# Sixteen quantised weight units turned by DMA transposes in SBUF instead of by TensorE and a ScalarE copy

**Trace summary.** The page is one execution under the profiler, slowest core; times in us unless marked ns, Lnnn a source line. Parts: engine busy times, 40 slices in busy tenths (PEclk is TensorE's granted clock), DMA queues, the critical chain, the costliest instruction groups (busy, mean ns, idle before and its releaser), DMA issues.

```text
span 1453.9 us, 24801 instructions; the slowest of 8 cores (1442.6 to 1453.9 us)
## 1 busy us (share of the span) xinstructions
PE 1278.6 (88%) x8592; PEld 832.5 (57%) x8592; DVE 1018.8 (70%) x1422; ACT 691.7 (48%) x1309; POOL 52.5 (4%) x91
## 2 busy tenths in 40 slices
PE   1869888988354588999999999999999999999997
PEld 1435545554132276576576685775765766757753
DVE  6478768677688526767767767667677677676757
ACT  6545646424355366264363463552644635536511
POOL 2400101000000000000000000000000000000000
PEclk9989999998555788999999999999999999999999
DMA  8976564685576291021221211212212112112121
GB/s 184 212 208 211 166 183 179 156 217 169 186 272 217 92 311 45 30 88 38 80 67 42 96 44 59 87 52 66 87 33 86 62 45 96 47 59 88 33 91 59
DMA packets 49177, 165.22 MB, mean 114 GB/s; under 512 B 6429, under 2 KB 8542, under 8 KB 44958
## 3 DMA queue, kind: packets, MB, share of 16 engines
q1 hardware_dynamic: 37358, 136.11, 28.6%
q0 software_dynamic: 11696, 27.53, 8.8%
HBM read 132.94 MB, written 42.21 MB: 120 GB/s over the span
## 4 chain that ended last, share of the span: by engine, by line
PE 70%; DVE 9%; DMA 9%; DVEq 5%; issue 3%; ACT 2%; SPq 0%; POOL 0%; another core or an unknown queue 0%; ACTq 0%; POOLq 0%
PE psA L935 30%; PE psB L953 29%; DMA gow<-gwT 3%; DMA hg_s<-Hg 3%; PE psA L787 2%; PE psB L816 2%; DVE wq L1064 1%; DVEq L1275 1%; DMA xa_t<-x 1%; PE psA L816 1%; PE psA L645 1%; PE psA L964 1%; DVEq L1318 1%; DVEq L1051 1%; DMA wst<-wpjP 1%
## 5 line engine op out<-in xcount | busy, mean ns | idle before, releaser
L935 PE MATMUL psA<-xqT_t,WfcT 128*128 128x256 bf16 x4096 | 461.0, 275 | 7.8 <-ACT xqT_t L1545 5.0
L935 PEld LDWEIGHTS psA<-xqT_t,WfcT 128*128 128x128 bf16 x4096 | 403.7, 99 | 67.2 <-issue 8.5
L953 PE MATMUL psB<-WpjT,hq_t 128*128 128x512 bf16 x1920 | 421.6, 379 | 0.0
L953 PEld LDWEIGHTS psB<-WpjT,hq_t 128*128 128x128 bf16 x1920 | 186.7, 98 | 216.7
L1555 ACT ACTIVATE h_t<-psA,bfc_t 128x256 f32<-128x256 f32 x512 | 215.2, 474 | 195.1 <-PE psA L935 189.1
L1112 DVE TENSOR_TENSOR acc_t<-acc_t,ab_t 128x512 bf16<-128x512 bf16 x224 | 95.3, 425 | 149.3 <-ACT ab_t L1566 140.8
L1134 DVE TENSOR_TENSOR hq_t<-h_t,rsb_t 128x2048 int16<-128x2048 f32 x64 | 146.4, 2288 | 62.7 <-PE psB L953 60.3
L1566 ACT ACTIVATE ab_t<-h_t 128x512 bf16<-128x512 f32 x256 | 161.0, 635 | 5.4 <-DVE acc_t L1112 5.4
L1571 ACT ACTIVATE xa_t<-xa_t,nmr_t,rstd_t 128x1024 f32<-128x1024 f32 x32 | 39.7, 1240 | 127.4 <-DMA xa_t<-x 127.4
L1545 ACT CAST xqT_t<-psA 128x512 bf16<-128x512 f32 x56 | 30.1, 589 | 122.8 <-PE psA L915 122.8
L1138 DVE TENSOR_TENSOR hq_t<-hq_t,scb_t 128x2048 bf16<-128x2048 int16 x64 | 78.4, 1225 | 6.2 <-issue 0.4
(11 more groups left out here) (169 smaller groups left out, 1331.5 us busy)
## 6 DMA issues: line engine op xcount, KB each, us to landing
xt<-x SPq DMA_DIRECT2D x32, 512.0 KB, 7.2
wst<-wfcP SPq DMA_DIRECT2D x16, 1024.0 KB, 9.8
wst<-wpjP SPq DMA_DIRECT2D x16, 1024.0 KB, 6.6
xa_t<-x SPq DMA_DIRECT2D x32, 512.0 KB, 3.5
x_t<-x SPq DMA_DIRECT2D x30, 512.0 KB, 3.5
out<-x_t SPq DMA_DIRECT2D x30, 512.0 KB, 2.6
wfc_s<-wq SPq DMA_DIRECT2D x16, 512.0 KB, 7.8
wpj_s<-wq SPq DMA_DIRECT2D x16, 512.0 KB, 6.1
```

The costliest lines, as they stand in the source:

```text
L935: last = e.matmul(psA.ap()[:, 512 * (q % 4) + TT * r: 512 * (q % 4) + TT * r + TT], WfcT.ap()[:, 1024 * t + 128 * s:1024 * t + 128 * s + 128],
L953: last = e.matmul(bankB(2 * a + nh), hq_t.ap()[:, TT * t + 128 * a:TT * t + 128 * a + 128], wp4[:, 8 * nh:8 * nh + 8, t, :], start=(t == 0 ...
```

**Starting point.**

- time, median of 3 runs: 1456.7 us (1452.51 to 1504.59)
- the profiled execution's own time: 1455.47 us
- its span, slowest core (3): 1453.9 us; cores 1442.6 to 1453.9 us
- mean granted TensorE clock of core 3: 0.937
- busy over the span: PE, PEld, DVE, ACT, POOL: 88%, 57%, 70%, 48%, 4%
- DMA: 165.22 MB, mean 114 GB/s

**Computes.**

```python
xn = _layernorm(x)
# s: chunks of 64 tokens, rfft over the chunk, 33 frequencies
#   the 4 lowest: block causal attention (q, k, v, o projections), mixed with alpha
#   the 29 others: depthwise causal conv (7 taps), gelu, 1024x1024 product, times
#                  g = sigmoid(mean(chunk) @ gate_w.T), plus the input; irfft
# ffn:
def block_quant(v, m_bits, bk):              # m_bits = 3, bk = 32, along K
    vb = v.reshape(*lead, K // bk, bk)
    amax = max(abs(vb), axis=-1)
    scale = exp2(floor(log2(amax)) - m_bits)
    return (round(vb / scale) * scale).reshape(v.shape)
def lowprec_linear(x, w, b, m_bits, bk):
    return einsum('bsk,nk->bsn', block_quant(x), block_quant(w)) + b
h = gelu(lowprec_linear(xn, w_fc, b_fc))     # w_fc (4096, 1024)
ffn = lowprec_linear(h, w_proj, b_proj)      # w_proj (1024, 4096)
out = x + s * silu(ffn)
```

**Modification.** Each of the 16 units is turned by one DMA with `transpose=True` from `wq` into `wab`, seen as 16 blocks of 128x128, issued on SyncE's queue (`turn_wu`), and stored from `wab`. `wab` is free in this stage (`act_wab` uses it from unit 16 on, and waits for the last store). `pe_wtr`, `act_wev` and the waits on them are gone; VectorE waits for the transpose of unit n - 2, not for its store, before it writes `wq` again. On SyncE, the transpose of unit m waits for the store of unit m - 1, and the store of unit m for its transpose.

```diff
--- before.py
+++ after.py
@@ -179,8 +179,7 @@
     wp_ld = sem("wp_ld")
     v_wfree = sem("v_wfree")
     v_wq = sem("v_wq")
-    t_wtr = sem("t_wtr")
-    s_wev = sem("s_wev")
+    wt_tr = sem("wt_tr")
     xa_ld = sem("xa_ld")
     v_xfree = sem("v_xfree")
     v_xq = sem("v_xq")
@@ -412,24 +411,16 @@
         load_wu(e, 0)
         e.wait_ge(gw_ld, 16)
         load_wu(e, 1)
-        for g in range(4):
-            m = 4 * g
+        for m in range(16):
+            n = 8 * (m // 4) + 2 * (m % 4) + 12
             load_wu(e, m + 2)
-            load_xt(e, 8 * g + 12)
-            load_xt(e, 8 * g + 13)
+            if m % 4:
+                turn_wu(e, m)
+            load_xt(e, n)
+            load_xt(e, n + 1)
+            if m % 4 == 0:
+                turn_wu(e, m)
             store_wu(e, m)
-            load_xt(e, 8 * g + 14)
-            load_xt(e, 8 * g + 15)
-            load_wu(e, m + 3)
-            store_wu(e, m + 1)
-            load_xt(e, 8 * g + 16)
-            load_xt(e, 8 * g + 17)
-            load_wu(e, m + 4)
-            store_wu(e, m + 2)
-            load_xt(e, 8 * g + 18)
-            load_xt(e, 8 * g + 19)
-            load_wu(e, m + 5)
-            store_wu(e, m + 3)
         for n in range(16, 20):
             load_wu(e, n + 2)
             store_wu(e, n)
@@ -530,13 +521,21 @@
             e.wait_ge(v_wfree, n - 1)
         e.dma_start(out=wstage(n), in_=wsrc(SEQ[n])).then_inc(wst_ld[n % 2], 16)
 
+    def turn_wu(e, n):
+        e.wait_ge(v_wq, n + 1)
+        if n >= 1:
+            e.wait_ge(wq_st[(n - 1) % 2], 16 * ((n - 1) // 2 + 1))
+        e.dma_start(out=wab.ap().rearrange("p (z k) -> p z k", k=128), in_=wqs(n),
+                    transpose=True).then_inc(wt_tr, 16)
+
     def store_wu(e, n):
         u = SEQ[n]
         if u >= 16:
-            e.wait_ge(s_wev, u - 15)
+            e.wait_ge(wt_tr, 16 * (n + 1))
+            e.dma_start(out=wdst(u), in_=wab.ap()).then_inc(wq_st[n % 2], 16)
         else:
             e.wait_ge(v_wq, n + 1)
-        e.dma_start(out=wdst(u), in_=wqs(n)).then_inc(wq_st[n % 2], 16)
+            e.dma_start(out=wdst(u), in_=wqs(n)).then_inc(wq_st[n % 2], 16)
 
     def load_x(e, n):
         if n == 0:
@@ -633,7 +632,6 @@
 
     def pe_qkv(e):
         e.wait_ge(s_ev, NSUB)
-        e.wait_ge(s_wev, 16)
         e.wait_ge(s_conv, 64)
         e.wait_ge(s_gbc, 16)
         e.wait_ge(v_h, 32)
@@ -667,8 +665,6 @@
         e.wait_ge(v_gm, g + 1)
         if g >= 1:
             e.wait_ge(v_h, 8 * g)
-        if g == 0:
-            e.wait_ge(s_wev, 1)
         for hf in range(2):
             for k in range(8):
                 last = e.matmul(bankB(hf)[0:64, :], GmT.ap()[:, 64 * k:64 * k + 64],
@@ -777,8 +773,6 @@
                 e.wait_ge(s_dw, dblk - 3)
         if z == 0:
             e.wait_ge(s_ev, 8 * g + 8)
-            if g >= 1:
-                e.wait_ge(s_wev, 4 * g)
         L = NL[comp]
         src = (cp_r if comp == 0 else cp_i)[g % 2].ap().rearrange(
             "p (k c l) -> p k c l", k=8, l=L)[:, dblk, :, :]
@@ -807,7 +801,6 @@
         e.wait_ge(pwr_ld if comp == 0 else pwi_ld, 16)
         if k % 4 == 0 and comp == 1:
             e.wait_ge(s_gate, k // 4 + 1)
-            e.wait_ge(s_wev, k + 1)
         if k >= 1:
             e.wait_ge(v_h, 2 * k - 1 + comp)
         for hf in range(2):
@@ -848,8 +841,6 @@
                 pe_conv(e, g, z)
                 if z == 8 and g >= 1:
                     pe_gate(e, g)
-                if z == 12:
-                    pe_wtr(e, 4 * g)
             for q in range(4):
                 k = 4 * g + q
                 n = 8 * g + 8 + 2 * q
@@ -862,17 +853,11 @@
                     pe_pw(e, k, 0)
                 if g < 3:
                     pe_dft(e, n)
-                if q == 3:
-                    pe_wtr(e, 4 * g + 3)
-                    if g < 3:
-                        pe_dft(e, n + 1)
+                if q == 3 and g < 3:
+                    pe_dft(e, n + 1)
                 pe_pw(e, k, 1)
                 if q < 3 and g < 3:
                     pe_dft(e, n + 1)
-                if q < 2:
-                    if q == 0:
-                        e.wait_ge(s_conv, 16 * g + 16)
-                    pe_wtr(e, 4 * g + 1 + q)
 
         pe_qkv(e)
         pe_scores(e, 0)
@@ -885,21 +870,6 @@
         pe_oproj(e)
         pe_xtr(e, 1)
         pe_ffn(e)
-
-
-    def wtr_ps(m):
-        return (psB if m % 4 == 0 else psA).ap().bitcast(BF16)[:, 0:2048]
-
-    def pe_wtr(e, m):
-        e.wait_ge(v_wq, m + 1)
-        if m >= 1:
-            e.wait_ge(s_wev, m)
-        if m % 4 == 0 and m >= 4:
-            e.wait_ge(s_gate, m // 4 + 1)
-        for z in range(16):
-            last = e.transpose(wtr_ps(m)[:, 128 * z:128 * z + 128],
-                               wqs(m)[:, 128 * z:128 * z + 128], I128b.ap())
-        last.then_inc(t_wtr, 1)
 
 
     def xtr_ps(n):
@@ -1060,7 +1030,10 @@
             e.tensor_scalar(wr16.bitcast(I16), wa16.ap().bitcast(I16), -1.0, RS_KH,
                             op0=AluOpType.mult, op1=AluOpType.add)
             e.drain()
-            e.wait_ge(wq_st[n % 2], 16 * (n // 2))
+            if n < 18:
+                e.wait_ge(wt_tr, 16 * (n - 1))
+            else:
+                e.wait_ge(wq_st[n % 2], 16 * (n // 2))
             e.tensor_tensor(dsti, src, wr16.unsqueeze(1).broadcast_to([128, 32, 64]),
                             op=AluOpType.mult).then_inc(v_wfree, 1)
         elif part == 1:
@@ -1509,10 +1482,6 @@
         src = bankA(n % 2)[:, 0:16 * LR].rearrange("p (c l) -> p c l", l=LR)[:, :, 0:L]
         e.activation(dst, src, AF.Gelu).then_inc(s_conv, 1)
 
-    def act_wev(e, m):
-        e.wait_ge(t_wtr, m + 1)
-        e.copy(wqs(m), wtr_ps(m)).then_inc(s_wev, 1)
-
     def act_gbc(e, k):
         e.wait_ge(t_gbc, k + 1)
         if k >= 1:
@@ -1526,6 +1495,8 @@
             e.wait_ge(v_wab, n - 17)
         if n == 17:
             e.wait_ge(v_ghl, 4)
+        if n == 16:
+            e.wait_ge(wq_st[1], 16 * 8)
         e.activation(wabs(n), wstage(n), AF.Abs, scale=ABS_SC).then_inc(s_wab, 1)
 
 
@@ -1634,8 +1605,6 @@
                     act_xnb(e, 8 * g + 9)
                 if z == 9 and g >= 1:
                     act_gate(e, g)
-                if z == 13:
-                    act_wev(e, 4 * g)
             if g == 0:
                 act_gate(e, 0)
             for q in range(4):
@@ -1646,14 +1615,10 @@
                     act_ev(e, n)
                     if q < 3:
                         act_xnb(e, n + 2)
-                if q == 3:
-                    act_wev(e, 4 * g + 3)
                 if g < 3:
                     act_ev(e, n + 1)
                     if q < 3:
                         act_xnb(e, n + 3)
-                if q < 2:
-                    act_wev(e, 4 * g + 1 + q)
         act_wab(e, 16)
         act_wab(e, 17)
         for i in range(8):
```

**Predicted.** In the mixer stage no engine was full, TensorE nearest its limit, transfers next; added transposes would fill the DMA engines and serialise the queue. Plus 45 us, minus 15 for TensorE, gives plus 30: 1487 us, between 1438 and 1570.

**Outcome.** New time over old: 1.0067, so slower.

The changed kernel takes 1467.7 us (median of 8 runs) against 1457.1 us before: 1.0067 of before, 95% interval 1.0040 to 1.0093, so about 10 us slower. The profiled execution took 1464.4 us, its slowest core (core 2) spans 1462.8 us.

The account below looks back on a forecast made before the run.

Parts of the forecast that it names:

- The direction: Whole kernel: slower, 1487 us; chances: slower by over 2% 0.53, within 2% 0.37, faster by over 2% 0.10.
- the mechanism that it gave most weight: Mixer stage, 63 to 335 us: sixteen transposes add 96 us to 180 us of DMA work, so other transfers come late.
- The price of a transpose: Mixer stage: each 512 KB DMA transpose takes about 6 us of the DMA engines, 16 x 6 = 96 us.
- the bulk rate: Opposite case, mixer: transposes at 1.5 us each, 24 us, fit the transfers' slack; kernel about 1440 us; no separate chance given.
- Full engines: Mixer stage: DMA work of 276 us against 272; full bursts run over; weights, x tiles and Hg stores come late.
- The serial chain: SyncE's queue, single buffer wab: transpose, store, next transpose take 18 us a unit against 17; with crowding, 45 us.
- nothing after 335 us is touched: After the mixer stage: no work changes there, and the stage's delay passes on whole to the kernel's end.
- TensorE's relief: Mixer stage: TensorE loses 56 us of transposes; at most 15 us of that shows in the end.

**Why the prediction was wrong.**

The forecast was 1487 us, 30 us slower; measured were 1467.7 us, about 10 us slower. The direction was right. The sum was three times too large, and the mechanism that it gave most weight was not the one that costs.

- **The main cause of the measured outcome.** Each DMA transpose is a link in a chain on SyncE's one queue: transpose, store from the single buffer `wab`, next transpose, with the weight loads behind them. Where its transposes land in time the chain costs next to nothing (1451.0 us, below). It breaks at the last four of the 16 units, because the transpose of unit 12 lands beside two 2 MB weight loads of GpSimd and takes 30.3 us instead of 5 to 9. The string of four then ends at 338 us, where ScalarE waits 21 us for the buffer, VectorE 16 us and TensorE 11 us behind it. With another buffer for ScalarE's next results and the second of these loads (that of the o projection) moved behind the transposes, the same chain gave 1451.0 us, 0.9977 of before; with another buffer alone, 1.0040. The move by itself did not make the kernel before faster (1.0036).
- **The price of a transpose was too high.** The forecast took 6 us of all DMA engines for each, between 1.5 us at the bulk rate and 15 us in pieces of 256 B at the fixed cost of the packets seen before. They are pieces of 256 B (33,280 more packets under 512 B, where 16 x 2,048 is 32,768), yet each transpose costs 4.2 us of all engines: SyncE's queue took 62.9% of 275 us, before 38.6%, and the difference over 16 is that. So a packet of 256 B takes about 0.033 us of an engine, not 0.12; the fixed cost read from large packets did not carry over. The Trainium skill, page "Advanced Engine Details and Errata", section "X-Bar Transpose (TRN2)", says that DMA transposes on this chip are as fast as regular DMAs. The trace doesn't agree: 4.2 us against the 1.5 us that 512 KB take at the queue's rate before (2.9 us a MB), nearly three times as much.
- **Full engines were taken for a late end.** The forecast added 96 us to 180 us of DMA work in a stage of 272 us and let bursts run over. The share did rise from 66% to 90%, but the sum stayed below the stage (180 and 67 us are 247), and the loads did not come later: weight loads landed in 7.9 us, where it had been 9.4. With the same transposes in flight and nobody waiting for their result, the kernel took 0.9987 of before, against 0.9963 with no turning: the crowding costs about 3.5 us, where the forecast had 45 us for it and the serial queue together.
- **The serial chain was seen, but put in the wrong place.** The forecast set 18 us a unit (10 to land, for which no row stood, and 7.8 for the store) against 17 us and let this add up over sixteen units. Landing was 7.0 and 4.5 us in the median, 11.5 us a unit, which fits. What counted was one slow landing near the end, and the buffer shared with the next user. The diff shows that wait (`act_wab` for unit 16 on the last store), and the forecast said instead that nothing after 335 us is touched. Another buffer took 0.27% of the 0.67% away by the slowest core, 4 us, in a difference whose intervals overlap; averaged over the eight cores it took 9 us of 11 (1458.1 down to 1448.9 us, before 1447.5).
- **TensorE's relief.** The forecast let 15 us of the 56 us of transposes that TensorE loses show. Leaving the turning out altogether gave 0.9963 of before, 5.4 us. The mixer's last product with the gate came 8.4 us earlier; VectorE's quantisation stages pass on about that (first FFN matmul 8.0 us earlier). The chain of waits of the kernel before, between 90 and 265 us, ran through VectorE, its drains (DVEq) and the stores of Hg more than through TensorE, so taking work from the busiest engine moved little:

```profile
by line: DMA hg_s<-Hg 13.9%; DVEq L1275 11.6%; PE psA L787 10.3%; PE psB L816 7.3%; PE psA L816 6.9%; issue 6.8%; DVE Hg L1345 4.9%; DVE wq L1079 4.3%; DVEq L1081 3.4%; DVE bns L1273 3.1%; DVEq L1067 3.1%; DVE wq L1082 2.7%; DVE bns L1274 2
```

From run to run the ratio goes: relief -0.37%, crowding +0.24% (0.9963 to 0.9987), the chain on SyncE's queue with its slow landing +0.53% (to 1.0040), the wait for the shared buffer +0.27% (to 1.0067). As steps from one run to the next they give +0.67% by construction, so the sum proves nothing. Each is a difference of ratios whose own intervals are 0.13 to 0.27% to either side, so the parts are rough; the step to 1.0040 is beyond them, and so is the gap between 1.0040 and 0.9977 on moving one load. About half of the step to 1.0040 is a slower average core (spans of 1444.1 to 1448.9 us), the rest a wider spread (the slowest went from 1450.0 to 1458.8 us), and what spreads the cores stays open.

**What to carry to other kernels.**

When work moves from an engine to a DMA, price first who waits for its landing, and what the issuing queue holds behind that wait; only then the DMA engines' busy share. Here 90% busy cost some 3.5 us, and one transpose landing in 30 us instead of 7 near the end of a stage, in a single buffer that the next stage reuses, cost 13 us (1.0067 of before, 0.9977 with another buffer and one bulk load moved). Look at what bulk loads are in flight beside the last transfers of a stage: moved by three rounds the load only hit a worse unit; moved out of the stage, with the other buffer, it gave the loss back. And look at the average core as well as the slowest: a wait that all cores share and a spread between them are two losses.

**What the hardware showed that was not expected.**

A DMA transpose of 128x2048 bf16 occupies the issuing engine's queue itself. Tile wab in the changed kernel (duration ns min/median/max on SyncE):

```profile
L528 SPq DMA_TRANSPOSE wab<-wq x16: 2896/4138/18041, 65.4 to 326.7; - x16
L535 SPq DMA_DIRECT2D wfc_s<-wab x16: 327/332/385, 85.8 to 335.6; - x16
```

A plain store of the same 512 KB is issued in 0.33 us, the transpose takes at least 2.9 us, and up to 18 us; 17.8 of the 30.3 us of unit 12's transpose are spent in issuing it, while GpSimd's 2 MB loads are in flight. With the o projection's load moved out of the stage this fell to 12.3 us, while the other 2 MB load was still in flight. Which resource holds the issue up was not tried. What stands behind it on the queue waits for that too: with the transposes kept but no store or load waiting for their result, SyncE's issue of the transpose held 23% of the chain between 262 and 345 us.

```profile
by line: SPq L528 22.6%; DMA wfc_s<-wq 18.4%; PE psA L643 16.8%; PE psA L809 6.6%; issue 6.3%; DVE wq L1052 6.0%; DVE wam L1014 5.2%; PE psB L650 4.2%; DVEq L1054 3.5%; DVE wq L1055 2.8%; DVEq L1021 2.2%; DVE Hg L1318 1.8%; PE psB L656 1.7%
```
